# A graph kernel: x prepared piece by piece ahead of the sort's preparation, and seven load slots in the gates

## The diff under test

In `prepare`, x is loaded in seven pieces of seven blocks by DMAs that ScalarE issues, and each piece is given its bias, its high part, its low part and its store right after the smallest index of each chunk is known, ahead of the rest of the sort's preparation. The bias add is moved from GpSimd to VectorE, and each fill with relu(b1) comes two pieces after its piece. The stores of the table come ahead of the sort's stores on the sync queue. In `gates`, the load slots go from three to seven; the PSUM slots, now called TURNS, stay three.

```diff
--- before.py
+++ after.py
@@ -215,7 +215,7 @@
         ps_base = n.ps("ps_base", [P, 512])
         ps_far = n.ps("ps_far", [P, 512])
 
-        loaded, x_loaded = n.sem("loaded"), n.sem("x_loaded")
+        loaded, x_loaded = n.sem("loaded"), [n.sem(f"x_loaded{q}") for q in range(NB // SEED)]
         ident0, pool_done, ones_set = n.sem("ident0"), n.sem("pool_done"), n.sem("ones_set")
         dve = n.sem("dve")
         min_ready, min_turned, diag_ready, base_spread = (n.sem("min_ready"), n.sem("min_turned"),
@@ -237,7 +237,12 @@
             sp.dma_start(b1[:], row(a["ee_b1"])).then_inc(loaded, 16)
             sp.dma_start(b2[:], row(a["ee_b2"])).then_inc(loaded, 16)
             sp.dma_start(eps[:], row(a["eps"])).then_inc(loaded, 16)
-            sp.dma_start(acc[:, :, 0:C], a["x"].rearrange("(b p) c -> p b c", p=P)).then_inc(x_loaded, 16)
+            table = dram["x_plus_b2"].rearrange("(b p) c -> p b c", p=P)
+            for q in range(QS):
+                blocks = slice(q * SEED, (q + 1) * SEED)
+                sp.wait_ge(low_ready, q + 1)
+                sp.dma_start(table[:, blocks, 0:C], high[:, q % 2]).then_inc(xb_stored[q % 2], 16)
+                sp.dma_start(table[:, blocks, C:2 * C], acc[:, blocks, C:2 * C]).then_inc(xb_stored[q % 2], 16)
             sp.wait_ge(base_ready, 1)
             sp.dma_start(dram["base"].unsqueeze(0), base_i[0:1]).then_inc(base_stored, 16)
             sp.wait_ge(base_stored, 16)
@@ -248,12 +253,6 @@
             sp.dma_start(dram["ow_in"], ow_in).then_inc(written, 16)
             sp.wait_ge(sort_ready, 1)
             sp.dma_start(dram["sort_in"], sort[:].rearrange("p c w -> p (c w)")).then_inc(written, 16)
-            table = dram["x_plus_b2"].rearrange("(b p) c -> p b c", p=P)
-            for q in range(QS):
-                blocks = slice(q * SEED, (q + 1) * SEED)
-                sp.wait_ge(low_ready, q + 1)
-                sp.dma_start(table[:, blocks, 0:C], high[:, q % 2]).then_inc(xb_stored[q % 2], 16)
-                sp.dma_start(table[:, blocks, C:2 * C], acc[:, blocks, C:2 * C]).then_inc(xb_stored[q % 2], 16)
             sp.wait_ge(written, 16 * 5)
 
         @block.gpsimd
@@ -270,12 +269,6 @@
             pool.wait_ge(ident0, 1)
             nc.gpsimd.affine_select(out=ident[:], in_=ident[:], compare_op=ALU.not_equal, fill=1.0, base=0,
                                     pattern=[[-1, P]], channel_multiplier=1).then_inc(pool_done, 1)
-            pool.wait_ge(loaded, 96)
-            pool.wait_ge(x_loaded, 16)
-            for q in range(QS):
-                blocks = slice(q * SEED, (q + 1) * SEED)
-                nc.gpsimd.tensor_tensor(acc[:, blocks, C:2 * C], acc[:, blocks, 0:C],
-                                        b2[:].unsqueeze(1).to_broadcast([P, SEED, C]), ALU.add).then_inc(xb_ready, 1)
 
         @block.tensor
         def _(pe):
@@ -292,19 +285,26 @@
 
         @block.scalar
         def _(act):
-            act.wait_ge(loaded, 96)
             for q in range(QS):
                 blocks = slice(q * SEED, (q + 1) * SEED)
-                act.wait_ge(acc_ready, q + 1)
+                act.dma_start(acc[:, blocks, 0:C], a["x"].rearrange("(b p) c -> p b c", p=P)[:, blocks, :]
+                              ).then_inc(x_loaded[q], 16)
+            act.wait_ge(loaded, 96)
+
+            def hidden_of_none(q):
+                act.wait_ge(xb_stored[q % 2], q // 2 * 32 + 32)
+                nc.scalar.activation(acc[:, q * SEED:(q + 1) * SEED, C:2 * C],
+                                     b1[:].unsqueeze(1).to_broadcast([P, SEED, C]), ACT.Relu)
+
+            for q in range(QS):
+                blocks = slice(q * SEED, (q + 1) * SEED)
                 if q >= 2:
-                    act.wait_ge(xb_stored[q % 2], q // 2 * 32)
+                    hidden_of_none(q - 2)
+                act.wait_ge(xb_ready, q + 1)
                 nc.scalar.activation(high[:, q % 2].bitcast(F32R), acc[:, blocks, C:2 * C], ACT.Copy
                                      ).then_inc(high_ready, 1)
-            for k in range(2):
-                act.wait_ge(xb_stored[k], (QS + 1 - k) // 2 * 32)
-            for q in range(QS):
-                nc.scalar.activation(acc[:, q * SEED:(q + 1) * SEED, C:2 * C],
-                                     b1[:].unsqueeze(1).to_broadcast([P, SEED, C]), ACT.Relu)
+            for q in range(QS - 2, QS):
+                hidden_of_none(q)
 
         @block.vector
         def _(v):
@@ -323,6 +323,26 @@
             v.tensor_copy(srcf[:], srci[:])
             then(v.tensor_copy(near, dsti[:]))
             v.tensor_reduce(chunk_min[:], chunks(near), AX, ALU.min).then_inc(min_ready, 1)
+            then(v.tensor_scalar(eps[:], eps[:], 1.0, None, ALU.add))
+
+            def low_parts(q):
+                blocks = slice(q * SEED, (q + 1) * SEED)
+                v.wait_ge(high_ready, q + 1)
+                v.wait_ge(acc_ready, q + 1)
+                v.tensor_tensor(acc[:, blocks, C:2 * C].bitcast(F32R), acc[:, blocks, C:2 * C], high[:, q % 2], ALU.subtract
+                                ).then_inc(low_ready, 1)
+
+            for q in range(QS):
+                blocks = slice(q * SEED, (q + 1) * SEED)
+                v.wait_ge(x_loaded[q], 16)
+                v.tensor_tensor(acc[:, blocks, C:2 * C], acc[:, blocks, 0:C],
+                                b2[:].unsqueeze(1).to_broadcast([P, SEED, C]), ALU.add).then_inc(xb_ready, 1)
+                if q:
+                    low_parts(q - 1)
+                v.wait_ge(xb_ready, q + 1)
+                v.scalar_tensor_tensor(out=acc[:, blocks, 0:C], in0=acc[:, blocks, 0:C], scalar=eps[:, 0:1],
+                                       in1=acc[:, blocks, C:2 * C], op0=ALU.mult, op1=ALU.add).then_inc(acc_ready, 1)
+            low_parts(QS - 1)
             v.tensor_tensor(loop[:], srcf[:], near, ALU.is_equal)
             v.tensor_single_scalar(tmp[:].bitcast(I32), srci[:], P - 1, op=ALU.bitwise_and)
             then(v.tensor_copy(ow_in, near))
@@ -383,19 +403,6 @@
             v.wait_ge(far_summed, 1)
             then(v.tensor_scalar(total[:], ps_far[0:1, 0:1], 1.0, float(TILES), ALU.min, ALU.mult))
             v.tensor_copy(t["far_count"][:, 1:2], total[:])
-
-            v.wait_ge(x_loaded, 16)
-            then(v.tensor_scalar(eps[:], eps[:], 1.0, None, ALU.add))
-            v.wait_ge(xb_ready, QS)
-            for q in range(QS):
-                blocks = slice(q * SEED, (q + 1) * SEED)
-                v.scalar_tensor_tensor(out=acc[:, blocks, 0:C], in0=acc[:, blocks, 0:C], scalar=eps[:, 0:1],
-                                       in1=acc[:, blocks, C:2 * C], op0=ALU.mult, op1=ALU.add).then_inc(acc_ready, 1)
-            for q in range(QS):
-                blocks = slice(q * SEED, (q + 1) * SEED)
-                v.wait_ge(high_ready, q + 1)
-                v.tensor_tensor(acc[:, blocks, C:2 * C].bitcast(F32R), acc[:, blocks, C:2 * C], high[:, q % 2], ALU.subtract
-                                ).then_inc(low_ready, 1)
 
 
 def sum_edges(nc, a, dram, t):
@@ -1849,7 +1856,7 @@
 
     acc, ident = t["acc"], t["ident"]
     KC = 2 * CC
-    LOADS = 3
+    LOADS, TURNS = SEED, 3
     with ExitStack() as s:
         n = Names(nc, "gates", s)
         w_x = n.sb("w_x", [P, KC, 2 * C])
@@ -1863,7 +1870,7 @@
         stats = n.sb("stats", [P, 6])
         mv, std, rstd = n.sb("mv", [P, NB, 2]), n.sb("std", [P, NB]), n.sb("rstd", [P, NB])
         eps = n.sb("eps", [P, 1])
-        ps_t = n.ps("ps_t", [P, LOADS, 2, C])
+        ps_t = n.ps("ps_t", [P, TURNS, 2, C])
         ps_g = n.ps("ps_g", [P, 2, 2 * C])
         weights, eps_set = n.sem("weights"), n.sem("eps_set")
         loaded = [n.sem(f"loaded{k}") for k in range(LOADS)]
@@ -1901,12 +1908,12 @@
         def _(pe):
             def turn(b):
                 pe.wait_ge(loaded[b % LOADS], (b // LOADS) * 32 + 32)
-                if b >= LOADS:
-                    pe.wait_ge(mixed, b - LOADS + 1)
+                if b >= TURNS:
+                    pe.wait_ge(mixed, b - TURNS + 1)
                 for c in range(CC):
-                    nc.tensor.transpose(ps_t[:, b % LOADS, 0, c * P:(c + 1) * P], acc[:, b, c * P:(c + 1) * P], ident[:])
+                    nc.tensor.transpose(ps_t[:, b % TURNS, 0, c * P:(c + 1) * P], acc[:, b, c * P:(c + 1) * P], ident[:])
                 for c in range(CC):
-                    mm = nc.tensor.transpose(ps_t[:, b % LOADS, 1, c * P:(c + 1) * P], h_t[:, b % LOADS, c, :], ident[:])
+                    mm = nc.tensor.transpose(ps_t[:, b % TURNS, 1, c * P:(c + 1) * P], h_t[:, b % LOADS, c, :], ident[:])
                 mm.then_inc(turned, 1)
 
             turn(0)
@@ -1935,7 +1942,7 @@
                 act.wait_ge(turned, b + 1)
                 if b >= 2:
                     act.wait_ge(multiplied, b - 1)
-                nc.scalar.activation(sums_t[:, b % 2].rearrange("p c n -> p (c n)"), ps_t[:, b % LOADS, 0, :], ACT.Copy
```

(3 more changed lines are left out.)

## The computation

```python
# first network, its edge sums
e = relu(edge_attr @ ee_w1 + ee_b1) @ ee_w2 + ee_b2        # edges without attributes: relu(ee_b1) @ ee_w2 + ee_b2
h = (1 + eps) * x + segment_sum(x[src] + e, dst)           # every node also has a self edge
...
# second network, its last part
a  = concatenate(segment_sum(feat_in[src] * iw, dst), segment_sum(feat_out[dst] * ow, src))
xi, hh = a @ W_x2i + b_x2i, h @ W_h2h
gate, new = sigmoid(xi[:, :C] + hh[:, :C]), tanh(xi[:, C:] + hh[:, C:])
h = new + gate * (h - new)
x = layernorm(x + h)
```

## The kernel as it stood

| what | before |
|---|---|
| median of 3 runs | 7180.24 us (7176.67 to 7199.97) |
| the profiled execution's own time | 7177.84 us |
| its span | 7176.1 us |
| granted TensorE clock over the span | 0.952 of full |
| preparation: last ScalarE fill ends | 162.2 us |
| edge sums: first gather | 169.4 us |
| gates: first and last turn (L1907) start | 6514.4 us, 7149.3 us |
| gates: TensorE idle before turns, waiting for the `h_t` load (L1907) | 260.5 us, 47 times |
| gates: spacing of 128x512 matmuls at full clock | 0.43 us |
| gates: granted clock, 6700 to 7100 | 0.74 to 0.76 |

### Profiler output for the unedited kernel

How to read it: one execution, slowest core, us unless ns; L and a number is a source line. 1 busy time by engine, 2 the same in 40 slices (tenths; PEclk the granted TensorE clock), 3 DMA queues, 4 the chain that set the end, 5 groups by cost and what they waited for, 6 DMA issues and landing times. The chain is left out here.

```text
span 7176.1 us, 107674 instructions
## 1 busy us (share of the span) xinstructions
PE 5909.5 (82%) x27431; PEld 3549.7 (49%) x27431; DVE 4908.5 (68%) x9899; ACT 2271.5 (32%) x4792; POOL 3446.2 (48%) x3259
## 2 busy tenths in 40 slices
PE   0888888888888788888887699999999999996665
PEld 0444444444444344445444366666666666663222
DVE  6889889998899734444444678787877777762222
ACT  1322223222232222223322044444444444441111
POOL 2777777777777500000000077777777777750000
PEclk9999999999999999999999799999999999997777
DMA  5888888888888700000001466565656565651001
GB/s 169 252 255 256 250 257 257 257 258 256 250 257 258 232 26 4 4 5 4 4 5 44 157 184 183 173 185 173 186 172 186 177 183 170 182 152 51 30 30 33
DMA packets 625565, 1106.48 MB, mean 154 GB/s; under 512 B 129764, under 2 KB 403367, under 8 KB 624935
## 3 DMA queue, kind: packets, MB, share of 16 engines
q0 software_dynamic: 207360, 637.22, 30.2%
q1 hardware_dynamic: 364118, 352.52, 15.5%
q10 hardware_dynamic: 53712, 112.61, 5.0%
HBM read 942.97 MB, written 159.03 MB: 154 GB/s over the span
## 5 line engine op out<-in xcount | busy, mean ns | idle before, releaser
L1510 POOL DMA_INDIRECT sum_rows<-feat_in,sum_index x1620 | 1750.6, 1081 | 2185.8 <-DMA sum_index<-in_src 1632.9
L544 POOL DMA_INDIRECT sum_terms<-x_plus_b,sum_index x1620 | 1666.5, 1029 | 643.2 <-issue 443.8
L1537 PE MATMUL sum_ps_out<-sum_part,sum_near 128*128 128x512 f32 (+1 forms) x2808 | 1266.4, 574 | 42.9 <-ACT sum_part L1618 30.7
L582 PE MATMUL sum_ps<-sum_terms,sum_hot 128*128 128x512 f32 x3240 | 999.8, 431 | 288.0 <-DMA sum_terms<-x_plus_b,sum_index 222.0
L1660 DVE SCALAR_TENSOR_TENSOR sum_rows<-sum_rows,sum_iw,sum_high 128x256 fp32r<-128x256 f32 x1620 | 672.8, 480 | 450.9 <-ACT sum_high L1610 449.7
L1610 ACT ACTIVATE sum_high<-sum_rows,sum_iw 128x256 fp32r<-128x256 f32 x1620 | 681.8, 496 | 857.9 <-DMA sum_rows<-feat_in,sum_index 824.1
L652 ACT ACTIVATE sum_terms<-sum_ps_h 128x512 fp32r<-128x512 f32 x812 | 485.7, 598 | 1443.3 <-PE sum_ps_h L567 1441.5
L582 PEld LDWEIGHTS sum_ps<-sum_terms,sum_hot 128*128 128x128 f32 x3240 | 569.1, 193 | 604.8 <-issue 274.3
L1527 PEld LDWEIGHTS sum_ps_part<-sum_right,sum_left 128*128 128x128 f32 x5292 | 681.6, 194 | 258.8 <-issue 149.2
L1527 PE MATMUL sum_ps_part<-sum_right,sum_left 128*128 128x128 f32 x5292 | 725.9, 279 | 87.3 <-DVE sum_right L1673 86.6
L1673 DVE TENSOR_SCALAR sum_right<-iota,sum_record 128x128 f32<-128x128 f32 x2646 | 755.1, 364 | 0.0
(11 more groups left out here) (226 smaller groups left out, 6845.6 us busy)
## 6 DMA issues: line engine op xcount, KB each, us to landing
hot<-sum_hot SPq DMA_DIRECT2D x162, 640.0 KB
sum_hot<-hot ACTq DMA_DIRECT2D x324, 320.0 KB
sum_near<-feat_out SPq DMA_DIRECT2D x702, 128.0 KB, 2.8
sum_attr<-in_edge_attr SPq DMA_DIRECT2D x324, 160.0 KB, 4.8
sum_terms<-x_plus_b,sum_index POOLq DMA_INDIRECT x1620
sum_rows<-feat_in,sum_index POOLq DMA_INDIRECT x1620
acc<-in_x SPq DMA_DIRECT2D x1, 6272.0 KB, 27.3
x_plus_b<-prep_high SPq DMA_DIRECT2D x7, 896.0 KB, 4.4
```

The costliest lines, as they stand in the source:

```text
L544: pool.indirect_dma_start(out=terms[:, r, j, 0, :, :].rearrange("p h c -> p (h c)"), out_offset=None, in_=dram["x_plus_b2"], in_offset=bas ...
L582: mm = nc.tensor.matmul(ps[:], hot[:, (u // RING) % 2, 2 * (u % RING) + j, :], terms[:, r, j, :, half, :].bitcast(F32R), start=v + j + hal ...
L1510: pool.indirect_dma_start(out=rows[:, r, j, :], out_offset=None, in_=dram["feat_in"], in_offset=bass.IndirectOffsetOnAxis(ap=index[:, g // ...
L1537: mm = nc.tensor.matmul(ps_out[:, k, 0:size, :].rearrange("p j n -> p (j n)"), near[:, c % WIN, k * P:(k + 1) * P], part[:, c % 2, 0:size, ...
```

## A guess before measuring

The prediction took gates to decide, its turns tied to loads waiting for freed slots and to a falling TensorE clock: 7180 - 235 (gates) - 26 (preparation) = 6919 us, range 6895 to 7030.

## Timing with the edit

New time over old: 0.9713, so faster.

The changed kernel takes 6977.7 us (median of 4 runs, 6961.7 to 6986.8) against 7178.45 us before: ratio 0.9713, 95% interval 0.9686 to 0.9741. Its profiled execution took 6961.74 us, with a span of 6959.6 us and a mean granted clock of 0.966.

A forecast was written before the change was run, and what follows sets the result against it.

The forecast's parts named there:

- the branch in which the clock gives nothing back: In gates, TensorE's clock still falls in each block: 7180 - 140 - 26 = 7014 us; no chance of its own given.
- 235 were forecast: In gates, a block takes 8.2 us instead of 13.2: 47 x 5.0 = 235 us, shorter wait and clock together.
- The load waited for its slot: In gates, seven load slots have the tile in time, taking 3.0 us of idle off each block: 140 us.
- The PSUM slot keeps 2.5 us: In gates, the turn still waits for `mixed` of three blocks earlier, as PSUM keeps three slots: 2.5 us stays.
- Idle of 2.5 us should not reach that point: In gates, the clock falls 3.1 to 4 us after TensorE stops, so the shorter idle should avoid half speed.
- forecast 26 us earlier: Preparation, ending at 162.5 us before, should end near 136, 26 us earlier.
- the largest term: In preparation, without GpSimd's bias add, small VectorE operations no longer take 3.88 us instead of about 0.2: 25 us.
- The end of the stage: In preparation, the 11.2 us fill hides behind the sort's preparation; the sort's store of about 9 us now ends it.
- VectorE's wait for the index loads: In preparation, some 7 us are lost as the index loads share bandwidth with x.
- its waits for ScalarE: In preparation, 20 us of VectorE waits for stores hide behind the sort's preparation.

## Looking back

### Why the prediction was right on the whole, and where it missed

The prediction was 6919 us with a range of 6895 to 7030; the measured time is 6977.7 us. The direction, the stage and the parts hold. The time itself is 59 us longer than the likeliest one, and it lies in the range because that also took in the branch in which the clock gives nothing back (7014 us). Two errors of opposite sign also met, which is luck: gates gave 171 us where 235 were forecast, preparation 36.5 where 26 were. The main cause of the gain is the load that gates no longer waits for: with the gates part of the change alone the kernel took 7010.35 us against 7176.71, and in the two traces 124 us of the 171 won in gates are TensorE's shorter wait.

**The load waited for its slot: right.** Before, a block could be loaded only when the block three earlier was mixed, and TensorE then stood through issue and landing. The prediction took 3.0 us a block off a wait of 5.5, 140 us in all. Measured, the wait went from 5.33 to 2.64 us in 46 blocks, 124 us. Of the 16 us too many, some 10 came in because the average it was worked out from held the 15.4 us wait for the first load, which the change leaves (16.2 us), and the rest because the wait that stays is 2.64 us and not 2.5. Seven slots are not what matters: with four load slots the stage took 465.7 us against 464.4 with seven.

**The PSUM slot keeps 2.5 us: right.** The turn still waited 2.64 us for VectorE in every block. With a fourth PSUM slot that wait was gone, a block took 5.52 us instead of 9.68, and the kernel 6768.4 us.

**"Idle of 2.5 us should not reach that point": wrong, and this is the step that failed.** It read a drop 3.1 to 4 us after TensorE stops as a limit on the length of a single pause. After the change TensorE stopped at 6711.7, restarted at 6714.4, and the granted clock fell from 2.4 to 1.2 GHz at 6715, in the middle of work, for some 3.5 us. Of 45 blocks behind such a pause, 41 had such a fall and were 10.0 to 10.1 us long; four had none and were 8.4 us long. So the stage was granted 0.85 of full on average (before 0.75), and the clock gave 47 us instead of the 95 that the prediction had in its 235. How much was left is measured: with two matmul statements (four instructions, 1.7 us), whose result nobody reads, put into the wait, idle fell to 0.83 us a block, the stage's clock no longer fell, blocks were 8.18 us apart, as the prediction had them (8.2), and the kernel took 6924.4 us. In the profiled executions that made gates 72 us shorter, although the turn still started 2.5 us after VectorE began its bias, as without the filling (2.6). This separates the two prices: pausing costs the wait and, behind it, the clock. The Trainium skill, "TensorE: Matmul & The Clock Gate", section "A second HAM failure mode: psum-queue depth-cycling", tells of a kernel whose TensorE pauses briefly between groups of matmuls, group after group, and so often that the clock goes back and forth between its two levels; the trace here agrees, with 2.64 us of pause in 9.68 us and a fall in 41 of 45 blocks. The other branch that the prediction named, a clock that falls as much as before, came out at 7014 us; the measured time lies between the two.

**Preparation: forecast 26 us earlier, measured 36.5.** The mechanism for the largest term was right. While GpSimd ran its adds (3.96 us each), VectorE's operations on 54 columns took 3.88 us each, as if one add let one through; without them they take 0.19 to 0.25, 24.5 us less in all. With only the bias add moved to VectorE, the kernel before ended its preparation 10.7 us earlier; 24.5 us less for the small operations and 13.6 more for the adds make 10.9. The Trainium skill, "GPSIMD Engine Reference", section "8. Key points", says that GpSimd shares its SBUF interfaces with VectorE, in contention with VectorE instructions that have two SBUF inputs or run in a two-port mode. That VectorE is held up while GpSimd works these rows bear out, at 3.88 us for 0.19; in which mode the slowed casts ran no run here shows. Three terms were sized wrong. The end of the stage: after VectorE's last operation came 18.4 us before (a last store to land and 11.2 us of fill) and 7.2 us come now, 11.2 us less in all, where the prediction had counted 11.2 off for the fill and 9 on for the last store, 2 us less: it left out that the old last store's landing goes too. VectorE's wait for the index loads grew by 1.7 us, not 7. And its waits for ScalarE, which itself waits for stores, went from 20.5 to 4.4 us, not to nothing. The measured sum: 24.5 (small operations), 11.2 (end of the stage) and 16.1 us (waits) less, 13.6 (adds) and 1.7 us (index loads) more, which is 36.5 us less. The end of the stage, the waits and the index loads are read from the traces before and after; no run takes them one by one.

### What to carry to other kernels

When a load waits for its slot and the slot is freed by the last step of a chain, one more slot takes issue and landing out of the chain, and here slots beyond that gave nothing; then look for the next resource tied to the same event. Here that was the PSUM slot: more load slots won 166 us, and one more PSUM slot on top about 200 us (ratio 0.9435 against 0.9713).
A pause of TensorE has two prices, its length and the clock behind it. Read the granted clock in small windows over a whole period, with what TensorE did before each fall, before a short pause is called harmless. Add up VectorE's waits and the tail of a stage by end times of the trace, not by the busy times of the operations in them.

### What the runs showed of the hardware that was not expected

The granted clock can fall after TensorE has restarted: behind pauses of 2.64 us it fell in 41 of 45 blocks, at moments from 0.2 us before the restart to 1.3 us after it, and stayed at half for some 3.5 us. The same pause can also pass without a fall: in four of the 45 it did, and such a block took 8.4 us instead of 10.1. With 0.83 us of idle in 8.36 us the clock stayed at full in every block.
Matmuls that compute nothing of use paid off: four of them a block, 1.7 us, made the stage 72 us shorter. Ten of them, 4.3 us, held the clock too, but outlasted the wait and gave all of it back.
